# Three picked columns instead of five in the 230-type relation pass of a four-layer graph network

**Profiler page.** One profiled execution on the slowest core, in us unless ns is written; L12 is line 12 of the kernel. 1 busy time (PEld: TensorE's weight loads), 2 busy tenths in 40 slices (PEclk: granted clock), 3 DMA queues, 4 the chain that ended last, 5 costly groups with the idle time before them and its releaser, 6 DMA issues.

```text
span 16379.6 us, 200223 instructions
## 1 busy us (share of the span) xinstructions
PE 12500.3 (76%) x63964; PEld 11309.1 (69%) x63964; DVE 12808.3 (78%) x13521; ACT 8100.7 (49%) x6941; POOL 11763.0 (72%) x12141
## 2 busy tenths in 40 slices
PE   6777777776699997799996677777777377777774
PEld 4555555554699996799996677777777366766664
DVE  6777777777577775677775788888888599999996
ACT  1111111111566664566664677777777255555552
POOL 6777777777677777677777666666666577777776
PEclk8888888888899998899998899999999677777776
DMA  1111111111122221122221122222222122222221
GB/s 35 28 28 28 28 28 28 28 28 27 34 39 40 40 38 31 35 40 40 38 40 34 42 47 47 47 47 47 47 47 47 35 62 62 62 62 62 62 62 37
DMA packets 806943, 678.59 MB, mean 41 GB/s; under 512 B 418919, under 2 KB 725495, under 8 KB 806245
## 3 DMA queue, kind: packets, MB, share of 16 engines
q1 hardware_dynamic: 418882, 550.00, 11.4%
q0 software_dynamic: 388000, 127.91, 9.0%
HBM read 510.85 MB, written 166.09 MB: 41 GB/s over the span
## 4 chain that ended last, share of the span: by engine, by line
POOL 55%; issue 19%; DVE 10%; DVEq 8%; PE 5%; DMA 0%; SPq 0%; ACT 0%; POOLq 0%; ACTq 0%
POOL deep L602 52%; DVEq L1003 5%; DVE big L1245 5%; PE PS L833 5%; POOL deep L611 3%; DVEq L1250 2%; DVEq L1188 1%; DVE acc L1185 1%; DVE acc L1519 1%; DVE big L1529 0%; DVE sml L1530 0%; DVE msg L1230 0%; DVE sml L1514 0%; DVE sel L1209 0%; PE PS L819 0%
## 5 line engine op out<-in xcount | busy, mean ns | idle before, releaser
L602 POOL DMA_INDIRECT deep<-table,idx x11625 | 11280.8, 970 | 4287.1 <-issue 3505.2
L761 PE MATMUL PS<-tparts,hot 125*128 125x400 f32 x22000 | 4157.9, 350 | 486.4 <-DVE big L1404 310.2
L761 PEld LDWEIGHTS PS<-tparts,hot 125*128 125x128 f32 x22000 | 4073.2, 192 | 570.9 <-DVE big L1404 391.8
L1245 DVE TENSOR_TENSOR big<-PS,deep 128x768 f32<-128x768 f32 (+4 forms) x2750 | 2985.7, 1086 | 1294.1 <-DMA deep<-table,idx 505.3
L833 PE MATMUL PS<-wx,hot 115*128 115x272 f32 x12500 | 1964.9, 321 | 776.1 <-DVE big L1245 775.4
L833 PEld LDWEIGHTS PS<-wx,hot 115*128 115x128 f32 x12500 | 1856.8, 218 | 897.8 <-DVE big L1245 897.8
L819 PE MATMUL PS<-tparts,rhot 125*128 125x400 f32 (+1 forms) x10000 | 2166.2, 380 | 236.4 <-ACT rhot L957 236.2
L819 PEld LDWEIGHTS PS<-tparts,rhot 125*128 125x128 f32 x10000 | 2059.4, 211 | 297.4 <-issue 241.1
L908 ACT ACTIVATE hot<-deep,ones_col 128x1536 fp32r<-128x1536 bf16 x1000 | 1445.1, 1469 | 1468.3 <-PE PS L761 1428.2
L718 PE MATMUL PS<-w0b_sb,big 128*128 128x256 f32 x6250 | 1811.5, 434 | 462.5 <-DVE big L1245 424.4
L718 PEld LDWEIGHTS PS<-w0b_sb,big 128*128 128x128 f32 x6250 | 1337.4, 221 | 962.3 <-DVE big L1245 506.2
(11 more groups left out here) (279 smaller groups left out, 9941.5 us busy)
## 6 DMA issues: line engine op xcount, KB each, us to landing
wide<-edge_types SPq DMA_DIRECT2D x250, 800.0 KB, 6.0
deep<-table,idx POOLq DMA_INDIRECT x11625
wide<-pick_codes SPq DMA_DIRECT2D x250, 352.0 KB, 3.5
running<-msg SPq DMA_DIRECT2D x250, 212.5 KB, 2.0
running<-msg SPq DMA_DIRECT2D x250, 200.0 KB, 2.0
running<-msg SPq DMA_DIRECT2D x125, 400.0 KB, 2.6
tabo<-pick_codes SPq DMA_DIRECT2D x250, 160.0 KB, 4.5
wide<-in_edge_attr SPq DMA_DIRECT2D x125, 200.0 KB
```

Source lines behind the costliest of these rows:

```text
L602: pool.indirect_dma_start(g[:, j, 0:GW[l]], None, tab_dram[l][:, :], bass.IndirectOffsetOnAxis(ap=idx[:, s, j:j + 1], axis=0)).then_inc(ga ...
L761: last = pe.matmul(o, poneh[0:NQ, m, c], tparts[0:NQ, k, m * JC:m * JC + JC], start=m == 0 and k == 0, stop=m == BK - 1 and k == 1)
L1245: dve.tensor_tensor(products(j), matv(l, j, n), xs, ALU.mult).then_inc(mats_free, 1)
```

**Old kernel.**

| | us |
|---|---|
| time, median of 3 | 16391.27 (16373.85 to 16396.69) |
| profiled execution, its time | 16381.68 |
| profiled execution, its span | 16379.6 |
| GpSimd busy | 11763.0 (72%) |
| VectorE busy | 12808.3 (78%) |
| TensorE busy, matmul | 12500.3 (76%) |
| ScalarE busy | 8100.7 (49%) |

**Task.**

```python
h_tan = log_map_zero(h_hyper, c)                                   # 12500 x 16
msg_tan = jnp.einsum('ei,eio->eo', h_tan[src], rel_weight[etype])  # 400000 x 16, 230 types
msg_tan = msg_tan + rel_emb[etype]
msg = exp_map_zero(msg_tan, c)
...
numer = jax.ops.segment_sum(wl[:, None] * msg, dst, num_segments=N)
denom = jax.ops.segment_sum(wl, dst, num_segments=N) + EPS
```

**Modification.** Pass 3 picks three columns by TensorE, in one group, and gathers 22 (before: five picked in two groups, 20 gathered). The picked group's PSUM banks become 5 to 7; before they were 0 to 2 for the first group and 4 to 5 for the second. The one-hot work on ScalarE and the load of the pick codes shrink to the picked columns. Pass 4 keeps its five picked columns.

```diff
-    PK = [0, 11, 11, 5, 5]
+    PK = [0, 11, 11, 3, 5]
...
-    RGRP = [[], [], [], [(0, 3), (3, 2)], [(0, 3), (3, 2)]]
+    RGRP = [[], [], [], [(0, 3)], [(0, 3), (3, 2)]]
...
-    RPK = PK[3]
-    assert PK[4] == RPK and 3 * (C + 1) * JR <= 1600
+    RPK = max(PK[3:])
+    assert 3 * (C + 1) * JR <= 1600
...
-    BANKS = [[(2 * (k % 2), 2) for k in range(8)], None, None, [(0, 3), (4, 2)] + [(4 * (i % 2), 4) for i in range(6)] + [(3, 1)],
+    BANKS = [[(2 * (k % 2), 2) for k in range(8)], None, None, [(5, 3)] + [(4 * (i % 2), 4) for i in range(6)] + [(3, 1)],
              [(0, 3), (3, 2), (5, 2), (0, 2), (2, 2), (4, 2), (6, 2), (3, 2), (7, 1)]]
...
                 if l >= 3:
-                    c0 = (NPK - RPK) * P
-                    sp.dma_start(rcodes[:, HOME[s], :],
-                                 code_dram[bass.ds(it * S + s, 1), c0:c0 + RPK * P].rearrange("a n -> (a n)").partition_broadcast(P)
+                    c0, w = (NPK - PK[l]) * P, PK[l] * P
+                    sp.dma_start(rcodes[:, HOME[s], 0:w],
+                                 code_dram[bass.ds(it * S + s, 1), c0:c0 + w].rearrange("a n -> (a n)").partition_broadcast(P)
                                  ).then_inc(rows_in[s], 16)
...
+                w = PK[l] * P
                 act.wait_ge(rows_in[s], it * 32 + (row_base(l) + 32))
                 for m in range(BK):
-                    act.activation(rdist[:, m, :], rcodes[:, HOME[s], :], ACT.Abs, bias=negbank[:, m:m + 1])
+                    act.activation(rdist[:, m, 0:w], rcodes[:, HOME[s], 0:w], ACT.Abs, bias=negbank[:, m:m + 1])
...
-                act.activation(rhot[:, :, :], rdist[:, :, :], ACT.Relu, bias=ones_col[:, 0:1], scale=-1.0).then_inc(poneh_ready, 1)
+                act.activation(rhot[:, :, 0:w], rdist[:, :, 0:w], ACT.Relu, bias=ones_col[:, 0:1], scale=-1.0).then_inc(poneh_ready, 1)
```

**Forecast.** Pass 3 was to pass from VectorE's limit (29.3 us a chunk) to GpSimd's 22 gathers (about 27.6 to 28.4 us): 0.9 to 1.7 us less over 125 chunks, 110 to 210 us, hence 16220 us, range 16150 to 16320.

**Outcome.** Run time went down by 1.0%.

The changed kernel takes 16215.52 us (median of 5, 16214.80 to 16223.59), the kernel before 16387.17 us (median of 5, 16373.85 to 16396.69). The ratio is 0.9899, with a 95% interval of 0.9888 to 0.9909: 1.0% faster.

A forecast was written before the change was run, and what follows sets the result against it.

The forecast's parts named there:

- its two causes: Pass 3, VectorE: one pick product and sum fewer (0.99 + 0.99 + some 0.2 us), and most of a 1.7 us wait gone.
- The new limit: Pass 3: the limit passes from VectorE to GpSimd, whose 22 gathers make a chunk about 27.6 to 28.4 us.
- The low end: Pass 3, GpSimd: 22 gathers at 1.256 us each, 27.6 us a chunk.
- VectorE's chain: Pass 3: VectorE sets the 29.3 us chunk before the change; its chain falls to about 25.5 to 26.5 us.
- the 1.7 us of wait: Pass 3: VectorE's wait per chunk for the first groups of matrices; picks in banks 5 to 7 remove most of it.
- The clock: Pass 3, first matrices: TensorE, idle until VectorE has read the picks, restarts at 0.50 (1.2 GHz), within the 1.7 us wait.
- The risk named: Pass 3: TensorE stalls at clock 0.50 behind gathers; 1.2 us not hidden gives 29.5 us a chunk, 16420 us; slower: chance 0.04.

**Why the prediction was right.**

The forecast was 16220 us, the kernel took 16215.5 us. The end of the sum was right for its reason; the split between its two causes was not.

**The main cause.** The gain comes from the new PSUM banks. Before the change each chunk (one of 125 steps) of the 230-type pass ran in a loop between VectorE and TensorE. VectorE's product over the first picks (the columns whose source rows TensorE selects) freed PSUM banks 0 to 2; only then could TensorE make two groups of matrices there and behind, for which VectorE then waited. The new banks cut this loop. Put back alone, with three picks and 22 gathers kept, the old banks gave 16391.5 us, ratio 0.9998 to the kernel before: no gain left. Dealt out anew alone, with five picks and 20 gathers kept (and the first group of matrices made one column smaller to fit), the banks gave 16201.9 us, ratio 0.9889, as much as the whole change (0.9899). The trade of two picks for two gathers added nothing that can be told from noise.

**The new limit: right.** The prediction had the pace pass to GpSimd, 22 gathers at 1.256 to 1.288 us, 27.6 to 28.4 us a chunk. Measured: 1.276 us, 28.06 us, and GpSimd idle for nothing but issue. The low end was a little too low: it spread 395.2 us of issue over all 1365 gathers, but 68 of these had waited for indices instead; over the other 1297 the issue is 0.305 us, which makes 1.27 us a gather. One gather more (two picks) gave 16388.4 us, one less (four picks) 16100.7 us, and two left out 15953.6 us. Without VectorE's sum over the picks the time stayed (ratio 0.9901, the changed kernel's is 0.9899).

**VectorE's chain: the step that failed.** The prediction took "one pick product and one pick sum from VectorE, 0.99 + 0.99 us and some 0.2 us around them" as 2.2 us off a chain that sets the chunk, and the banks as at most the 1.7 us of wait beside it. But in the old banks that work lay beside TensorE's matmuls and set nothing: with the second pick's sum left out of the kernel before, the time was 16386.0 us, ratio 1.0003, and VectorE's wait grew by 1.07 us a chunk. Four picks in the old banks gave a ratio of 1.0000, three with only 20 gathers 0.9998. The loop took 29.3 us in all of them. The wait of 1.7 us was what was left over after VectorE's other work, not what the banks cost; with three picks it is 3.8 us. By the prediction's account the same three picks in the old banks would have left VectorE 29.3 - 2.2 = 27.1 us, less than the 28.1 us of the gathers, and so nearly the whole gain; measured was none. The total came out because 2.2 us of work and 1.7 us of wait together are the room between the loop and VectorE's own work: a chain of 29.3 - 3.9 = 25.4 us, where two gathers left out showed at most 25.6 us. The wrong split did no harm only because both parts were changed together, and because GpSimd ends the chunk at 28.1 us in any case.

**The clock: seen, but given no price.** The prediction named the restart at 0.50 only as a part of the 1.7 us of wait. With extra matmuls that keep TensorE busy until shortly before it is needed (old banks, three picks, 20 gathers) the granted clock was 0.99 and the kernel took 16127.0 us, ratio 0.9844, against 0.9998 without them: 2.0 us a chunk are the clock alone, more than the wait in the profile. The 32 matmuls of the first two groups of matrices took 6.52 us on average without the extra ones and 4.46 us with them; that difference is the 2.0 us.

**The risk named.** The prediction feared that TensorE would stand still while VectorE waits for gathers, fall to the low clock and hold up the groups that follow. It does fall to 0.50 there, after 4.27 us of standstill in one such wait, but the 0.75 us a chunk that VectorE then waits is hidden: the chunk is that of the gathers.

**What it missed.** In the old banks fewer picks did nothing. With the banks apart each pick fewer shortens VectorE's work and adds a gather of 1.28 us to GpSimd's: the chunk is 27.9 us for five picks (VectorE sets it), 26.9 us for four and 28.1 us for three (GpSimd sets both). Four is the best split of those run, 16100.7 us and a ratio of 0.9821, against 0.9899 for the changed kernel.

**What to carry to other kernels.**

A short wait inside a busy engine's chain can be the visible end of a loop through another engine. Before work is counted as gain, ask whether it lies on the path or beside that wait: if it is beside it, the wait grows by what is taken away. PSUM banks should be dealt so that the first matmuls of the next stage do not need a bank that is read just before, and once that is done the work should be split again between the engines that are then the limit.

**What the runs showed of the hardware.**

- TensorE's granted clock was at its lower level (0.50, that is 1.2 GHz) after it had stood still for 8 us (three picks in the old banks), and mostly stayed at the upper one (2.4 GHz) when 32 extra matmuls left about 2 us of standstill: mean 0.99, and the matmuls that followed were fast in 65 of 73 chunks. With 24 extra matmuls, about 3 us, it went either way from chunk to chunk of one execution (fast in 22 of 70 with 22 gathers a chunk, in 3 of 69 with 20; why was not found out). The Trainium skill says the same of the direction (TensorE: Matmul & The Clock Gate, Part 1: "the default state is throttled, and activity releases the throttle"), and this trace agrees. It also says there, of the first matmuls of a kernel, that for modelling the ramp penalty is under 1% of a typical kernel span. Here, where the ramp comes back in each of 125 chunks of one pass, holding the clock took the ratio from 0.9998 to 0.9844, 1.5% of the time.
- The same page of the Trainium skill, under "Loop structure matters more than you think", has VectorE's copy out of PSUM as something that "doesn't break PE warmth". The loop shown there has the next matmuls follow immediately. In the old banks they could not, since they needed the very banks that VectorE read, and the clock did fall to 0.50 in that wait of 8 us.
- In the 230-type pass an indirect gather occupied GpSimd for 961 to 987 ns on average from kernel to kernel (0.94 us in the median, up to 1.57 us), with 0.30 us of issue ahead of each where it waited for nothing else: about 1.27 to 1.29 us a gather. In the changed kernel it was 1.276 us there and 1.287 us in the 90-type pass. That alone set the changed kernel's pace in the 230-type pass.
- Extra matmuls that nobody reads made a complete kernel faster: with 22 gathers and three picks in the old banks 16316.4 us, ratio 0.9954, against 16391.5 us and 0.9998 without them.
